# Expert stage: gates fetched per pair of experts, x of a later group ahead of gated products, last fold over two sums

### Which function is being tuned?

```python
xn = (x - mu) * jax.lax.rsqrt(var + EPS) * gamma + beta      # x: 4096 tokens of 64
logits = jnp.einsum('bsd,de->bse', xn, Wr) + br
top_vals, top_idx = jax.lax.top_k(logits, 2)
w = jax.nn.softmax(top_vals, axis=-1)
w_full = jnp.einsum('bsk,bske->bse', w, jax.nn.one_hot(top_idx, 8, dtype=w.dtype))
for e in range(8):
    h = jax.nn.gelu(jnp.einsum('bsd,dh->bsh', xn, W1[e]) + b1[e], approximate=False)   # 64 -> 128
    y_e = jnp.einsum('bsh,hd->bsd', h, W2[e]) + b2[e]                                  # 128 -> 64
    y = y + y_e * w_full[..., e, None]
```

### What does the change do?

In the expert stage three things change. The gates of a group are fetched in eight transfers of 128 KB rather than two of 512 KB, with a semaphore for each pair of experts, so that a gated product waits only for its pair's gates; the second group's transfers are issued when the first group's second pair has landed rather than all of it. VectorE makes x of group g+4 ahead of the first gated product of group g+1 rather than behind it; ScalarE's half of it, and the turning and copying of the next gates, come one step earlier. In the last group VectorE adds the pairs up in two sums, the fold is made over these two rather than over four gated products, and the fold of the group before it is made behind the last down product. That group's result on VectorE follows its sum of pairs.

```diff
--- before.py
+++ after.py
@@ -221,7 +221,7 @@
         xt_done = sem("xt_done"); xT_ready = sem("xT_ready"); lg_done = sem("lg_done")
         tanh_ready = sem("tanh_ready")
         dve_gate = sem("dve_gate"); s_gate_d = sem("s_gate_d")
-        s_gate = [sem("s_gate0"), sem("s_gate1")]
+        s_gate = [[sem(f"s_gate{u}{k}") for k in range(4)] for u in range(2)]
         gt_done = sem("gt_done"); gT_ready = sem("gT_ready")
         hid_done = sem("hid_done"); hid_ready = sem("hid_ready"); y_done = sem("y_done")
         gy_ready = sem("gy_ready"); sum_step = sem("sum_step")
@@ -292,14 +292,15 @@
 
             def gates_in(g):
                 wait(sp, gy_ready, (g - 1) * 4)
-                rows = gate_d[g // 2, :, g % 2, :].rearrange("(k a) c -> a k c", a=2)
-                for par in range(2):
-                    sp.dma_start(gateb[par * D:par * D + D, g % 2, :, :],
-                                 rows[par:par + 1, :, :].broadcast_to([D, 4, GC])).then_inc(s_gate[g % 2], 16)
+                for k in range(4):
+                    for par in range(2):
+                        sp.dma_start(gateb[par * D:par * D + D, g % 2, k, :],
+                                     gate_d[g // 2, 2 * k + par:2 * k + par + 1, g % 2, :].broadcast_to([D, GC])
+                                     ).then_inc(s_gate[g % 2][k], 16)
 
             gates_out(0)
             gates_in(0)
-            sp.wait_ge(s_gate[0], 32)
+            sp.wait_ge(s_gate[0][1], 32)
             gates_in(1)
             for p in range(NG // 2):
                 if p + 1 < NG // 2:
@@ -860,8 +861,7 @@
             def gated(g, k):
                 u = g % 2
                 dve.wait_ge(y_done, g * 4 + k + 1)
-                if k == 0:
-                    dve.wait_ge(s_gate[u], 32 * (g // 2 + 1))
+                dve.wait_ge(s_gate[u][k], 32 * (g // 2 + 1))
                 dve.scalar_tensor_tensor(out=gy[:, u, k, :], in0=bank[3 + k][:, :], scalar=b2_f[:, k:k + 1],
                                          in1=gateb[:, u, k, :], op0=ALU.add, op1=ALU.mult).then_inc(gy_ready, 1)
 
@@ -898,19 +898,22 @@
                 gated(g, 3)
                 add_pairs(g, 2)
                 add_halves(g)
+                if g + 4 < NG:
+                    expert_input(g + 4, 0)
                 gated(g + 1, 0)
                 if g + 4 < NG:
-                    expert_input(g + 4, 0)
                     expert_input(g + 5, 1)
                 gated(g + 1, 1)
+                add_pairs(g + 1, 0)
+                gated(g + 1, 2)
                 if g + 2 < NG:
-                    add_pairs(g + 1, 0)
-                gated(g + 1, 2)
-                finish(g, bank[7])
+                    finish(g, bank[7])
                 gated(g + 1, 3)
+                add_pairs(g + 1, 2)
                 if g + 2 < NG:
-                    add_pairs(g + 1, 2)
                     add_halves(g + 1)
+                else:
+                    finish(g, bank[7])
 
             for p in range(NG // 2):
                 experts(p)
@@ -1131,9 +1134,9 @@
                         xT_copy(2 * p + 4 + (n - 13) // 2, bank[2])
                     if more and n == 7:
                         tanh_gap(p + 1)
-                    if later and n in (11, 12):
-                        x_upper(2 * p + 4 + n - 11, n - 11)
-                    if more and n == 10:
+                    if later and n in (10, 11):
+                        x_upper(2 * p + 4 + n - 10, n - 10)
+                    if more and n == 9:
                         gT_copy(p + 1)
 
         @block.tensor
@@ -1432,11 +1435,11 @@
                 mm.then_inc(fin_done, 1)
 
             def finish_last(g):
-                for k in range(4):
-                    pe.wait_ge(gy_ready, g * 4 + k + 1)
+                for k in range(2):
+                    pe.wait_ge(sum_step, 2 * g + k + 1)
                     for t in range(TG):
-                        mm = pe.matmul(bank[2][:, t * D:(t + 1) * D], gy[:, g % 2, k, t * P:(t + 1) * P], fold[:, :],
-                                       start=(k == 0 and t == 0), stop=(k == 3 and t == TG - 1))
+                        mm = pe.matmul(bank[2][:, t * D:(t + 1) * D], gy[:, g % 2, 2 * k, t * P:(t + 1) * P], fold[:, :],
+                                       start=(k == 0 and t == 0), stop=(k == 1 and t == TG - 1))
                 mm.then_inc(fin_done, 1)
 
             turn_x(2, 0, bank[2])
@@ -1463,11 +1466,12 @@
                         pair(g - 1, 3)
                     if e % 2 == 1 and e >= 3:
                         pair(g, (e - 3) // 2)
-                    if more and n == 10:
+                    if more and n == 9:
                         turn_gate(p + 1)
-                    if e == NX - 1 and g > 0:
+                    if e == NX - 1 and 0 < g < NG - 1:
                         finish(g - 1)
             pair(NG - 1, 3)
+            finish(NG - 2)
             finish_last(NG - 1)
```

### What does the profiler show before the change?

The page is one execution under the profiler, slowest core; times in us unless marked ns, Lnnn a source line. Parts: engine busy times, 40 slices in busy tenths (PEclk is TensorE's granted clock), DMA queues, the critical chain, the costliest instruction groups (busy, mean ns, idle before and its releaser), DMA issues.

```text
span 245.0 us, 3925 instructions
## 1 busy us (share of the span) xinstructions
PE 222.5 (91%) x1255; PEld 93.1 (38%) x1258; DVE 175.3 (72%) x463; ACT 136.9 (56%) x246; POOL 79.3 (32%) x187
## 2 busy tenths in 40 slices
PE   7799988869889999999989999996499999999995
PEld 7445547523233333333242332421152343332335
DVE  5587899579996868886968876447248967966641
ACT  2577761356655555555566536774047667757640
POOL 5422072035363636363698283480000000000000
PEclk9999997589999999999999999997679999999999
DMA  0460000000000000000000000175446454547401
GB/s 17 100 113 3 3 1 3 0 0 0 0 4 0 0 3 0 0 3 1 0 4 1 0 0 3 34 142 147 86 117 127 93 137 102 150 105 174 114 0 43
DMA packets 13939, 11.22 MB, mean 46 GB/s; under 512 B 8526, under 2 KB 9818, under 8 KB 13914
## 3 DMA queue, kind: packets, MB, share of 16 engines
q1 hardware_dynamic: 13534, 10.94, 19.3%
q10 hardware_dynamic: 386, 0.04, 0.1%
HBM read 9.80 MB, written 1.18 MB: 45 GB/s over the span
## 4 chain that ended last, share of the span: by engine, by line
PE 68%; DVE 15%; DMA 7%; ACT 4%; issue 3%; SPq 0%; POOL 0%; DVEq 0%; POOLq 0%; ACTq 0%
PE bank L1271 12%; PE bank L1421 9%; PE bank L1317 8%; PE bank L1258 8%; DMA gateb<-gate_d 6%; PE bank L1243 6%; PE bank L1281 5%; PE bank L1289 3%; PE bank L1430 3%; PE bank L1176 2%; PE bank L1198 2%; PE bank L1145 2%; PE bank L1185 2%; PE bank L1234 2%; PE bank L1438 2%
## 5 line engine op out<-in xcount | busy, mean ns | idle before, releaser
L1109 ACT ACTIVATE hid<-bank,b_f,down 128x512 f32<-128x512 f32 x64 | 47.1, 773 | 26.0 <-PE bank L1317 25.9
L677 DVE TENSOR_TENSOR om<-bank,causal_q 128x512 f32<-128x512 f32 x64 | 40.8, 681 | 6.2 <-PE bank L1258 6.2
L865 DVE SCALAR_TENSOR_TENSOR gy<-bank,b_f,gateb 128x512 f32<-128x512 f32 x32 | 23.8, 748 | 24.5 <-PE bank L1421 18.2
L1421 PE MATMUL bank<-hid,w 128*64 128x512 f32 x128 | 36.4, 648 | 1.8 <-DVE gy L865 1.8
L1012 ACT ACTIVATE qh<-bank 128x512 f16<-128x512 f32 x32 | 19.1, 596 | 22.8 <-PE bank L1243 22.8
L1271 PE MATMUL bank<-om,s 128*64 128x512 f32 x128 | 31.2, 606 | 0.0
L705 DVE TENSOR_TENSOR ql<-bank,qh 128x512 f16<-128x512 f32 x32 | 22.1, 690 | 11.7 <-ACT qh L1012 11.4
L1317 PE MATMUL bank<-xT,w_hi 128*128 128x512 f16 x64 | 25.5, 398 | 0.0
L1317 PE MATMUL bank<-xT,w_lo 128*128 128x512 f16 x64 | 25.2, 394 | 0.0
L1017 ACT ACTIVATE aT<-bank 128x512 f32<-128x512 f32 x32 | 19.1, 598 | 8.2 <-PE bank L1271 8.1
L1258 PE MATMUL bank<-qh,sTm 64*128 64x512 f16 x64 | 22.0, 379 | 1.5 <-DVE om L677 0.8
(11 more groups left out here) (221 smaller groups left out, 396.7 us busy)
## 6 DMA issues: line engine op xcount, KB each, us to landing
gateb<-gate_d SPq DMA_DIRECT2D x16, 512.0 KB, 6.7
out_dram<-res SPq DMA_DIRECT2D x8, 128.0 KB, 1.9
w_raw<-in_L_ffn_W_dram SPq DMA_DIRECT2D x2, 256.0 KB
q_raw<-in_L_attn_Q_dram SPq DMA_DIRECT2D x2, 128.0 KB, 4.0
w<-in_L_ffn_W_dram SPq DMA_DIRECT2D x1, 256.0 KB
e_raw<-in_L_attn_E_dram SPq DMA_DIRECT2D x1, 128.0 KB
gate_d<-gT SPq DMA_DIRECT2D x4, 32.0 KB, 1.8
hid<-in_itok_BS_dram SPq DMA_DIRECT2D x5, 16.0 KB
```

What stands on the lines that cost most here:

```text
L677: dve.tensor_tensor(om8[:, n, :, :], bank[OM_BANK[n % 4]][:, :].rearrange("p (h t) -> p h t", t=P), causal_q[:, :].unsqueeze(1).broadcast_ ...
L865: dve.scalar_tensor_tensor(out=gy[:, u, k, :], in0=bank[3 + k][:, :], scalar=b2_f[:, k:k + 1], in1=gateb[:, u, k, :], op0=ALU.add, op1=ALU ...
L1109: act.activation(hid[:, e, :], bank[e % 2][:, :], ACT.Gelu, bias=b1_f[:, e:e + 1], scale=down[:, 1:2]).then_inc(hid_ready, 1)
L1421: mm = pe.matmul(bank[3 + k][o:o + D, :], w2[:, 2 * k + par, :], hid[:, 2 * k + par, :], start=True, stop=True)
```

### How fast was the old version?

| | us |
|---|---|
| time, median of 3 runs | 247.32 (246.12 to 247.9) |
| the profiled execution's own time | 246.74 |
| its span | 245.0 |
| TensorE (PE) busy | 222.5 (91%) |
| VectorE (DVE) busy | 175.3 (72%) |
| ScalarE (ACT) busy | 136.9 (56%) |

### What happened to the run time?

The edit saved 3.9% of the run time.

The changed kernel took 237.30 us (median of 4 runs, 236.18 to 238.67); the kernel before took 247.22 us beside it (246.12 to 247.9). The ratio is 0.9605, with a 95% interval from 0.9531 to 0.968: 9.9 us faster. The profiled execution took 238.34 us, with a span of 236.6 us.

A forecast was written before the change was run, and what follows sets the result against it. TensorE was taken to bound the expert stage, except where held up by gates at the start and the last fold. Gains 7.0 + 1.7 + 0.3 = 9.0 us, 9.3 with some clock, gave 238.0 us (235.4 to 240.6, 8 in 10).

The forecast's parts named there:

- The start: Start of the expert stage: first gates there before VectorE is free, x of group 4 turned earlier, 7.0 us gained.
- The stop that should remain ahead of x: TensorE at the start of the expert stage: a stop of about 1.4 us before x of group 4 stays.
- The clock: Around TensorE's stops at the stage's start: part of the slow clock stays, some given back, 9.0 to 9.3 us.
- The forecast's bound: Same place: without the remaining stop before x, up to 2.5 us more (9.00 us by 0.30, an estimate).
- The last fold: End of the expert stage: 16 instructions in 1.9 us, not 32 in 3.73; net gain 1.7 us.
- The middle: Next pair of groups in the expert stage: a smaller gain from x, a few tenths, 0.3 us in the sum.
- The strongest way to the other side: Gates in every group: eight small transfers land much later, waits return, 251 us; slower by over 1% had chance 0.02.

### Why was the prediction right, and where it missed?

The forecast was 238.0 us (235.4 to 240.6); 237.3 us was measured, against 247.2 before. The main cause of the 9.9 us is the fetching of the gates per pair of experts, each gated product waiting for its own pair's. Done alone, it took 8.67 us off the stage's first stretch, from the first down product of group 0 to the fourth of group 1 (26.78 to 18.11 us), where the whole change took 9.30. Over the whole time it made 5.6 us alone (3.8 to 7.4), still the largest part. These differences in the first stretch are between single profiled executions; with only the last fold changed, which leaves the code of this stretch as it was, it took 26.01 us, 0.77 less than before.

**The start, 7.0 us forecast.** The reasoning was that the first gates would be there before VectorE is free, so that its work on the first group starts 3.05 us earlier, x of group 4 is made right behind it, and TensorE turns it 7.0 us earlier. Counted from the first down product, x was turned at 11.66 us, not 18.64: 6.98 us. The stop that should remain ahead of x, 1.4 us, was 1.32.

What does it, by experiments in this first stretch: with two large transfers per group, the second group's asked for at once, and x in its new place, it was 21.86 us against 26.78 before; with small transfers and one wait for a whole group 20.66; with a wait for each pair 17.48. In that order, early asking and the order of x give 4.92 us, the small size 1.20, the finer wait 3.18; another order would share them out otherwise. Up to the turning of x the three are 4.24, 1.05 and 1.69 us, the 6.98; the rest is the clock behind it. The order of x is the lesser part: alone it took 4.59 us, but beside the gates only 0.63 (18.11 less 17.48, both with the clock at 1.00), since both shorten the same stop. A gated product needs a quarter of its group's gates, and in the changed kernel the first quarter was there when VectorE ended its routing.

**The clock, 0.3 us forecast.** This is the step that missed: "so I expect part of the slow clock to stay". None stayed. The granted clock was 1.00 from 166 to 184 us, where it had been 0.73 and 0.70. From the turning of x to the fourth down product of group 1 the same work took 5.82 us at the full 2.4 GHz, 8.14 us before with a part of it at 1.2 GHz: 2.32 us, not 0.3. With only the last fold changed, so with the old code in this stretch, the same work took 7.57 us, and against that the clock's part is 1.75 us. No row stood behind the 0.3. The forecast's bound, up to 2.5 us more if the clock stayed up, was the case that came; its own working, 9.00 us by 0.30, gives 2.7. With only the order of x changed the clock fell too; with only the gates changed it stayed up in the profiled execution.

The page "TensorE: Matmul & The Clock Gate" of the Trainium skill (Part 1, the table of the two states) knows two levels, 1.2 and 2.4 GHz, and the trace agrees: down products take 1.08 us or some 1.9 us. It calls the number of matmuls that pass before the clock rises "run-variable"; no rise was read here, but the fall varied too. In two executions with the same code in this stretch, the first down product of group 1 took 1.91 us after a stop of 1.81, and 1.08 us after one of 1.59.

**The last fold, 1.7 us forecast.** Measured 1.66, and 1.67 with the fold changed alone. The fold over two sums took 1.80 us, not 3.73. The fold of group 6, now just ahead of it, took 1.04 us and covered the new sum of pairs: TensorE has no wait between the two.

**The middle, a gain of a few tenths forecast.** Wrong in sign: the middle of the stage, from the fourth down product of group 1 to the third of the last group, took 0.68 us more (52.83, not 52.15). TensorE's wait for x there, 0.35 us, did go. In the timeline of the kernel before it stands in the brackets, the idle time ahead of the instruction:

```profile
196.80 0.40 PE L1298 MATMUL bank<-ident,x 128*128 128x128 f16 x4 [0.35 <-DVE x L711]
```

But with x the turning of the next gates had been moved one step earlier, ahead of the end of VectorE's routing, and TensorE waited 0.87 and 0.56 us for it. With that one step put back, the middle took 51.94 us: 0.89 less, and 0.21 less than before, so the forecast gain is there without it. A wait of 0.33 us remained. It also stands in the kernel with the gates alone, whose middle took 52.46 us: TensorE now comes to this place earlier, before VectorE has ended its routing.

**The strongest way to the other side, 251 us.** Eight small transfers could land so late that the wait for gates comes back in every group. It didn't: in the changed kernel VectorE waited for gates nowhere, and a transfer of 128 KB landed in a median of 3.0 us where one of 512 KB had taken 6.7. The page "DMA: Bandwidth & Descriptors" of the Trainium skill (Rules for kernel authors) advises at least 1 MiB per transfer for bandwidth and to coalesce small ones, which it calls mostly overhead under 64 KB. By the first of these the change would lose; the pieces of 128 KB here say otherwise. With a wait for the whole group in both, 1 MB in eight pieces released VectorE 7.74 us after its first issue, and in two pieces after 8.78.

**The sum.** The forecast had 9.3 us off. In the profiled executions the stage shows 9.30 + 1.66 - 0.68 = 10.28 us, and the runs 9.9. Two misses, 2.0 us too little for the clock and about 1 us too much for the middle, partly offset each other. That the total came within 0.7 us is in that part luck.

### What carries over to other kernels?

Where an engine waits for a large transfer of which its next instruction needs a part, split transfer and semaphore along what each instruction uses: here the finer wait was worth more (3.18 us, 1.49 of them a clock that did not fall) than the quicker landing (1.20 us). Value two remedies for the same stop together, not by adding them (8.67 and 4.59 us alone, 9.30 together). And look at every step that is moved along with the one meant: a transpose one place too early cost 0.89 us.

### What was not expected of the hardware?

- The length of one stop doesn't tell whether the clock falls. In the kernel before, TensorE went on at 166.60 after a stop of 1.81 us, and the clock fell within the next half microsecond. In these windows of 0.5 us the granted clock is the third number from the end:

```profile
166.00:166.50 0.50, 0.00 (x0) 0.00 (x0) 0.50 (x2) 0.19 (x1) 0.00 (x0) 1.00 0.00 0
167.00:167.50 0.50, 0.50 (x4) 0.00 (x0) 0.47 (x2) 0.00 (x0) 0.00 (x0) 0.50 0.42 152
```

  After a stop of 1.85 us with the order of x alone, the down product still took 1.08 us, and the clock fell within 1.5 us of its start, ahead of the second stop. With the gates alone it stayed at 1.00 through a stop of 2.02 us. All kernels whose clock fell had two stops within 10 us, but in two of them it had fallen before the second came, so a second stop isn't needed. What decides isn't settled here.
- Before the first changed instruction executes, the profiled executions already differ: the expert stage's first down product started between 156.48 and 160.12 us in eight kernels whose code for the work ahead of it is the same. The kernel before was the earliest of them. That scatter is more than most parts of the change are worth, and is why the parts are compared within the stage. Even there a stretch with a fallen clock repeated only to 0.77 us, where the others repeated to 0.01.
